# Projections of q, k and v in rounded high and low parts, in a cross-attention and routed feed-forward kernel

## The chip, the core and the metric

The kernel runs on one core of a Trainium2 chip. A core has a matrix engine (PE, whose weight loads are shown apart as PEld), a vector engine (DVE), a scalar engine (ACT), a general engine (POOL) and a queue engine (SP) that issues most DMAs. The engines run their own instruction lists in order and wait for one another by semaphores. The metric is the device time of one execution in microseconds (us); lower is better.

## What is computed

Sixteen sequences of 128 tokens, 256 features, in fp32. A LayerNorm without gain of `x` goes into a 16-head cross-attention (head depth 16) over the context, then a residual, then a second LayerNorm, a routing of the 2048 tokens to 8 experts of 256 tokens each by repeated top-k, an expert MLP (256 to 1024 to 256, tanh GELU), and a second residual.

```python
qh = _split_heads(q @ wq + bq)      # q = layernorm(x)
kh = _split_heads(k @ wk + bk)      # k = v = ctx
vh = _split_heads(v @ wv + bv)
attn = softmax(qh kh^T / sqrt(16))
x = x + (attn vh) @ wo + bo
# then: scores = norm @ centroids.T; 8 x top_k(256); routed expert MLP; scatter back
```

## The kernel before

The sequences are taken in four groups g of four (512 tokens a group). For each group the program has these pieces, by the names in the list `order`:

- **XN**: LayerNorm of the group's `x` on DVE, in seven pieces (statistics L770 and L776, an inverse root by Newton steps L742 to L754, the result `xn` L794). It takes in all of a group at once in the opening, and is spread over slots of the attention later.
- **TR**: four 128x128 transposes on PE (L1058) per half of the features, for the context (`c0`, `c1`) and for `xn` (`x0`, `x1`), into one of three rotating PSUM banks `misc`. ACT copies each half into `cT` or `xT` (L635), in fp32, and that frees the bank.
- **QK**: the projections `k0`, `k1`, `q0`, `q1` on PE (L1070), each two products of 128 rows by 512 columns in fp32 with weights `w_perm` (columns permuted once, by DVE for wk and by ACT for wq, L413). PE waits for both halves of `cT` or `xT`. Each fp32 product shows as two matmul instructions in the trace. Three bf16 parts of the result are then made: ACT the first (L651), DVE the remainder `rem` (L808), ACT the middle (L611), POOL the last (L528).
- **V**: the projection of v on PE (L1081), two pieces of four products of 256 columns each in fp32, with `wv_sb` as it was loaded; DVE adds the bias into `v_pad` (L818).
- **STACK**: 24 DMAs a group from SP, which lay the bf16 parts out as `q_st` and `k_st`.

The attention itself runs in slots, **QUAD** (t, j): scores of four heads (L1095), their maximum on DVE (L825), and, two sequences later in the list, the transposed scores (L1110), exp on ACT (L664) and the values product (L1125). `MAXT` (L1152) transposes the maxima, which SP writes into `q_st` (L478) ahead of the transposed scores. Each slot carries a few pieces of the later stages and at most one piece of XN, one of TR, QK or V and one of STACK for a group that comes later.

Every engine walks the same list `order` and executes, in this order, those pieces in which it has a part. The opening is

`XN(0), TR c0, c1, VEC, QK k0, k1, STACK, TR x0, x1, QK q0, q1, STACK, V(0), XN(1), TR c0, c1 and QK k0, k1 of group 1`,

and the slots follow. In the slots of the first two sequences stand TR x0, x1, QK q0, q1 and V of group 1. `VEC` transposes bias vectors and centroids once. After the attention come routing (DVE and PE) and the expert MLP, whose first product already runs as three products of rounded high and low parts (`HALVES`, L1234, type fp32r, one instruction each), whose second is fp32 (L1248). POOL makes `slot_iota`, a table that routing compares with (L511), at the start of the program.

Of the kernel before, what the change touches and what calls it, by code (L numbers as in the profile page):

```python
# [16 lines left out]
def xattn_routed_ffn(nc, x, ctx_in, wq, bq, wk, bk, wv, bv, wo, bo, cent, ln_g, ln_b, w1, b1, w2, b2, out):  # L17
    NB, S, D = x.shape
    NH, DH = 16, 16
    E, _, F = w1.shape  # L20
    T = NB * S
    CAP = T // E
    KC = D // P
# [29 lines left out]
    FIRST = 5  # L53
# [8 lines left out]
    with ExitStack() as ctx:  # L62
        def sb(name, shape, dt=F32):
            return ctx.enter_context(nc.sbuf_tensor(name, shape, dt))

        def sem(name):
            return ctx.enter_context(nc.semaphore(name))
# [11 lines left out]
        slot_iota = sb("slot_iota", [P, P, NB], F16)  # L79
# [5 lines left out]
        w_sb = {n: sb(f"{n}_sb", [P, KC, D]) for n in ("wv", "wo")}  # L85
        NV = E * FC + 2 * KC
        w_perm = sb("w_perm", [P, 2, KC, KC, DH, NH // KC])
        vec_rows = sb("vec_rows", [NV, P])
        cent_rows = sb("cent_rows", [E, D])
# [25 lines left out]
        for n, w in enumerate(("wq", "wk")):  # L115
# [3 lines left out]
        on = sb("on", [P, 2, D])  # L119
        onT = sb("onT", [P, 2, KC, P])  # L120
# [101 lines left out]
        first = pieces(0)  # L222
        order = (xn_pieces(0) + first[:KC] + [("VEC", 0, 0)] + first[KC:2 * KC + 1] + stack_pieces(0, 1, 0) + stack_pieces(0, 1, 1) +
                 first[2 * KC + 1:] + stack_pieces(0, 0, 0) + stack_pieces(0, 0, 1) + [("XLOAD", 2, 0), ("XLOAD", 3, 0)] + v_pieces(0) + xn_pieces(1) + pieces(1)[:FIRST])
# [25 lines left out]
        reader = {"VEC": "act", "TR": "act", "QK": "rem", "V": "dve", "MAXT": "act", "OUTT": "act", "ROWT": "act", "NORM": "dve",  # L250
# [10 lines left out]
        frees = {"act": 0, "dve": 0, "rem": 0}  # L261
# [70 lines left out]
        consts = sem("consts")  # L332
        k_ones = sem("k_ones")
# [13 lines left out]
        misc_free = {"act": sem("misc_free_act"), "dve": sem("misc_free_dve"), "rem": rem_ready}  # L347
# [72 lines left out]
        def _(sp):  # L420
# [20 lines left out]
            sp.wait_ge(consts, 8)  # L441
# [50 lines left out]
        def _(pool):  # L492
# [18 lines left out]
            pool.iota(slot_iota[:, :, :], [[1, P], [0, NB]], 0, 0, **opt).then_inc(consts, 1)  # L511
# [89 lines left out]
        def _(act):  # L601
# [26 lines left out]
            for what, i, sub in order:  # L628
                if what == "TR":
                    dst, c = {"x": xT, "c": cT}[sub[0]], int(sub[1])  # L630
# [4 lines left out]
                    act.copy(dst[:, c, :], b[:, :]).then_inc(free, 1)  # L635
                elif what == "VEC":
# [4 lines left out]
                    permute(act.copy, 0).then_inc(perm_ready["q"], 1)  # L641
# [90 lines left out]
        def _(dve):  # L732
# [300 lines left out]
        def _(pe):  # L1033
# [95 lines left out]
            for what, i, sub in order:  # L1129
# [153 lines left out]
```

## Time and profile before

| | us |
|---|---|
| median of three runs | 365.79 (365.38 to 366.41) |
| the profiled execution | 368.76 |
| its span, first to last instruction | 366.9 |
| PE busy | 301.7 (82%) |
| DVE busy | 211.9 (58%) |
| ACT busy | 167.3 (46%) |
| POOL busy | 150.1 (41%) |

The span has three stretches: an opening up to the first transposed scores at 52.7 us, the attention up to about 200 us, and routing with the experts up to the end. Of the chain of work that ended last, PE holds 61%, DMA 13%, DVE 9%. Busy shares are means over stretches with different limits, so the chain and the timelines say more than they do.

### The profile page before, as it was taken

Reading aid. Unit: us, or ns where it says so; the run is one execution under the profiler, and the core shown is the slowest. Engines: PE = TensorE matmul, PEld = TensorE weight load, DVE = VectorE, ACT = ScalarE, POOL = GpSimd, SP = SyncE. Lnnn points to the kernel's source line nnn. Section 1 sums busy time; section 2 is a strip of 40 time slices with the busy share of each in tenths; the row PEclk is TensorE's granted clock in tenths of the full one; section 3 lists DMA queues with packets and bytes.
Section 4 is the critical chain, followed back from the end, with each engine's and each line's share of the span. In section 5 each row is a group of like instructions: output and inputs, shape, how many; then the busy total and the mean of one; then the engine's idle time right before and its main releaser. Section 6 shows DMA issues by size and latency. Waiting matters only on the chain.

```text
span 366.9 us, 7190 instructions
## 1 busy us (share of the span) xinstructions
PE 301.7 (82%) x2505; PEld 232.7 (63%) x2505; DVE 211.9 (58%) x830; ACT 167.3 (46%) x351; POOL 150.1 (41%) x274
## 2 busy tenths in 40 slices
PE   2878678699997999999954223999998999999993
PEld 1444266376765587777743112979796979789892
DVE  2538476428955568787484675557676666651100
ACT  2344315356356557687745042335444453527330
POOL 6161500132325344445211413535656575757422
PEclk9999886989998999999995555699999999999999
DMA  7567955621341335401121961026262727370200
GB/s 216 168 173 208 252 129 158 232 69 51 101 136 50 94 88 151 144 30 63 41 78 74 350 234 59 0 59 229 89 230 86 257 69 272 104 234 14 88 29 29
DMA packets 36411, 47.11 MB, mean 128 GB/s; under 512 B 4684, under 2 KB 30616, under 8 KB 36248
## 3 DMA queue, kind: packets, MB, share of 16 engines
q1 hardware_dynamic: 33680, 40.32, 35.8%
q0 software_dynamic: 2048, 6.29, 5.6%
q8 instruction: 20, 0.33, 0.4%
q10 hardware_dynamic: 648, 0.05, 0.1%
q14 instruction: 15, 0.12, 0.1%
HBM read 27.57 MB, written 6.29 MB: 92 GB/s over the span
## 4 chain that ended last, share of the span: by engine, by line
PE 61%; DMA 13%; DVE 9%; issue 5%; ACT 4%; SPq 3%; POOL 2%; ACTq 1%; DVEq 0%
PE bank L1234 13%; PE bank L1248 8%; PE bank L1070 7%; DMA probs<-rows_d,idx 5%; PE bank L1125 5%; PE bank L1172 4%; PE bank L1081 3%; PE bank L1110 3%; DMA q_st<-m_rows 3%; PE bank L1095 3%; SPq L463 2%; PE bank L1209 2%; PE bank L1158 2%; PE bank L1184 2%; PE bank L1195 2%
## 5 line engine op out<-in xcount | busy, mean ns | idle before, releaser
L1234 PE MATMUL bank<-hT_hl,w_hi 128*128 128x256 f32 x256 | 53.3, 307 | 2.6 <-DVE hT_hl L1025 2.6
L825 DVE TENSOR_REDUCE mx<-bank 128x4 f32<-128x512 f32 x64 | 43.6, 685 | 18.5 <-PE bank L1095 18.5
L664 ACT ACTIVATE probs<-bank 128x512 f32<-128x512 f32 x64 | 38.2, 596 | 34.0 <-PE bank L1110 33.3
L528 POOL TENSOR_TENSOR hml<-rem,hml 128x512 bf16<-128x512 f32 x16 | 18.3, 1154 | 66.3 <-ACT hml L611 66.3
L724 ACT ACTIVATE rem<-bank,vec_cols 128x256 f32<-128x256 f32 x64 | 30.4, 475 | 32.6 <-PE bank L1234 32.6
L1234 PEld LDWEIGHTS bank<-hT_hl,w_hi 128*128 128x128 f32 x256 | 41.4, 198 | 3.8 <-DVE hT_hl L1025 2.8
L1248 PE MATMUL bank<-w_late,rem 128*128 128x256 f32 x160 | 39.1, 387 | 0.0
L1234 PE MATMUL bank<-hT_hl,w_lo 128*128 128x256 f32 x128 | 36.9, 289 | 0.0
L1248 PEld LDWEIGHTS bank<-w_late,rem 128*128 128x128 f32 x160 | 28.8, 191 | 3.0
L1125 PE MATMUL bank<-probs,v_pad 128*32 128x128 f32 x512 | 28.2, 295 | 2.2 <-ACT oT L675 2.0
L574 POOL TENSOR_TENSOR w_lo<-w_late,w_hi 128x512 fp32r<-128x512 f32 x20 | 25.1, 1283 | 11.2 <-DVE hT_hl L1025 11.2
L808 DVE SCALAR_TENSOR_TENSOR rem<-bank,qk_cols,hml 128x512 f32<-128x512 f32 x16 | 11.9, 750 | 30.5 <-ACT hml L651 15.8
L1110 PE MATMUL bank<-q_st,k_st 98*128 98x128 bf16 x256 | 26.1, 226 | 3.4 <-DMA q_st<-m_rows 3.2
L1095 PEld LDWEIGHTS bank<-k_st,q_st 96*128 96x128 bf16 x256 | 19.9, 104 | 13.3 <-issue 8.4
L954 DVE TENSOR_REDUCE cnt<-bank 128x15 f32<-128x60 f32 x49 | 10.8, 221 | 29.6 <-PE bank L1195 29.1
L1095 PE MATMUL bank<-k_st,q_st 96*128 96x128 bf16 x256 | 26.1, 228 | 2.0 <-DVE mx L825 2.0
L651 ACT ACTIVATE hml<-bank,qk_cols 128x512 bf16<-128x512 f32 x16 | 11.0, 687 | 32.5 <-PE bank L1070 32.5
L1195 PE MATMUL bank<-cmp,ones_b 128*128 128x60 bf16 x196 | 15.2, 204 | 12.8 <-DVE cmp L948 10.7
L1234 PEld LDWEIGHTS bank<-hT_hl,w_lo 128*128 128x128 f32 x128 | 25.3, 198 | 0.0
L615 ACT ACTIVATE hT_hl<-bank,vec_cols 128x256 fp32r<-128x256 f32 x16 | 8.2, 560 | 36.1 <-PE bank L1218 36.1
L1195 PEld LDWEIGHTS bank<-cmp,ones_b 128*128 128x128 bf16 x196 | 10.8, 105 | 20.2 <-DVE cmp L948 16.4
L1248 PE MATMUL bank<-w_own,rem 128*128 128x256 f32 x96 | 23.6, 388 | 0.0
(156 smaller groups left out, 651.3 us busy)
## 6 DMA issues: line engine op xcount, KB each, us to landing
w_late<-in_L_ffn_w_dram SPq DMA_DIRECT2D x10, 1024.0 KB, 7.8
k_st<-hml SPq DMA_DIRECT2D x48, 128.0 KB, 2.4
q_st<-hml SPq DMA_DIRECT2D x48, 128.0 KB, 2.4
w_own<-in_L_ffn_w_dram SPq DMA_DIRECT2D x6, 1024.0 KB, 7.8
rows_d<-rows SPq DMA_DIRECT2D x16, 256.0 KB, 2.1
c_sb<-in_ctx_dram SPq DMA_DIRECT2D x4, 512.0 KB, 4.0
x_sb<-in_x_dram SPq DMA_DIRECT2D x4, 512.0 KB, 7.3
c_sb<-in_L_ffn_b_dram SPq DMA_DIRECT2D x1, 1024.0 KB, 5.7
```

The source lines that it names most:

```text
L528: pool.tensor_tensor(hml[:, n, 2, :, c, :], halves(rem[:, n, c, :]), hml[:, n, 1, :, c, :], ALU.subtract).then_inc(l_ready, 1)
L574: pool.tensor_tensor(w1_piece(w1_lo[e % 2], c), w1_piece(w1_sb[e % NW], c), w1_piece(w1_hi[e % 2], c).bitcast(F32), ALU.subtract).then_inc ...
L664: act.activation(probs[:, n % 4, :], t_bank[n % 2][:, :], ACT.Exp, scale=SCALE).then_inc(exp_done, 1)
L724: act.activation(hid[:, f, :], bank[4 + n % 2][:, 0:CAP], ACT.Gelu_apprx_tanh, bias=vec_cols[:, n:n + 1]).then_inc(gelu_done, 1)
L825: dve.tensor_reduce(mx[:, i % 2, sub * HQ:(sub + 1) * HQ], s_bank[n % 2][:, :].rearrange("p (h k) -> p h k", h=HQ), AX.X, ALU.max).then_in ...
L1070: ins = pe.matmul(b[:, :], w_perm[:, "qk".index(n), k, c].rearrange("p d h -> p (d h)"), src[:, k, :], start=(k == 0), stop=(k == KC - 1))
L1095: ins = pe.matmul(s_bank[n % 2][:, k * P:(k + 1) * P], q_st[0:STACK, sl, h, tok:tok + P], k_st[0:STACK, sl, h, tok:tok + P], start=True, s ...
L1110: ins = pe.matmul(t_bank[n % 2][:, k * P:(k + 1) * P], k_st[0:SR, sl, h, tok:tok + P], q_st[0:SR, sl, h, tok:tok + P], start=True, stop=True)
L1125: ins = pe.matmul(a_bank[2 * DH * k:2 * DH * (k + 1), j * P:(j + 1) * P], v_pad[:, g % 2, i % GB, h, :], probs[:, n % 4, k * P:(k + 1) * P ...
L1195: ins = pe.matmul(count_bank[:, 0:NT * w], ones_b[:, :], cmp[:, :, g * w:(g + 1) * w], start=(g == 0), stop=(g == COUNT_PARTS - 1))
L1234: ins = pe.matmul(bank[4 + n % 2][:, 0:CAP], w1_hl[a][:, c, f * P:(f + 1) * P], hT_hl[:, b, c, :], start=(c == 0 and k == 0), stop=(c == K ...
L1248: ins = pe.matmul(out_bank[:, h * D:(h + 1) * D], hid[:, f, h * P:(h + 1) * P], w2_sb[e % NW][:, f, :], start=(f == 0), stop=(f == FC - 1))
```

## The change

The fp32 products of QK and V become three fp32r products each: high weight by high token, high by low, low by high. `w_perm`, `cT` and `xT` get a further axis for the two parts, `wv_hl` is new. A high part is the copy that was there, now with a rounded destination; a low part is the source minus the high part.

- ACT copies the high half of a transpose (as before); **DVE now subtracts the low half from the same bank** (`TR` in DVE's list), and the bank is free, and QK may start, only after that (`low_ready`).
- DVE subtracts the low parts of the weights: of wk ahead of everything, of wq at `VEC`, and it makes both parts of wv at a new piece `WV` ahead of V(0).
- `slot_iota` shares memory with `v_pad` and is made by POOL after the attention; `wv`, `cent_rows`, `hT` and `res` move into other buffers.

```diff
-                 first[2 * KC + 1:] + ... + [("XLOAD", 2, 0), ("XLOAD", 3, 0)] + v_pieces(0) + xn_pieces(1) + pieces(1)[:FIRST])
+                 first[2 * KC + 1:] + ... + [("XLOAD", 2, 0), ("XLOAD", 3, 0), ("WV", 0, 0)] + v_pieces(0) + xn_pieces(1) + pieces(1)[:FIRST])
...
-        reader = {"VEC": "act", "TR": "act", "QK": "rem", ...
+        reader = {"VEC": "act", "TR": "low", "QK": "rem", ...
...
+            pool.wait_ge(av_done, NQ * NB)
+            pool.iota(slot_iota, [[1, P], [0, NB]], 0, 0, **opt).then_inc(slots_ready, 1)
...
-                    act.copy(dst[:, c, :], b[:, :]).then_inc(free, 1)
+                    act.copy(dst[:, 0, c, :], b[:, :]).then_inc(high_ready, 1)
...
-            permute(dve.tensor_copy, 1).then_inc(perm_ready["k"], 1)
+            seq(permute(dve.tensor_copy, 1))
+            seq.wait()
+            permute_low(dve, 1).then_inc(perm_ready["k"], 1)
+            lows = 0
             for what, i, sub in order:
-                if what == "XN":
+                if what == "TR":
+                    dst, c = {"x": xT_hl, "c": cT_hl}[sub[0]], int(sub[1])
+                    b = full(what, i, sub)
+                    lows += 1
+                    dve.wait_ge(high_ready, lows)
+                    dve.tensor_tensor(dst[:, 1, c, :], b[:, :], dst[:, 0, c, :].bitcast(F32), ALU.subtract).then_inc(low_ready, 1)
+                elif what == "VEC":
+                    dve.wait_ge(perm_high, 1)
+                    permute_low(dve, 0).then_inc(perm_ready["q"], 1)
+                elif what == "WV":
+                    dve.wait_ge(wqkv_in["wv"], 16)
+                    seq(dve.tensor_copy(wv_hl[:, 0], w_sb["wv"]))
+                    seq.wait()
+                    dve.tensor_tensor(wv_hl[:, 1], w_sb["wv"], wv_hl[:, 0].bitcast(F32), ALU.subtract).then_inc(wv_ready, 1)
+                elif what == "XN":
...
-                pe.wait_ge(misc_free["act"], freed_at[use_no["TR", g, last]])
+                pe.wait_ge(low_ready, freed_at[use_no["TR", g, last]])
                 b = claim("QK", g, sub)
                 for k in range(KC):
-                    ins = pe.matmul(b[:, :], w_perm[:, "qk".index(n), k, c].rearrange("p d h -> p (d h)"), src[:, k, :],
-                                    start=(k == 0), stop=(k == KC - 1))
+                    for m, (w, t) in enumerate(HALVES):
+                        ins = pe.matmul(b[:, :], w_perm[:, w, "qk".index(n), k, c].rearrange("p d h -> p (d h)"), src[:, t, k, :],
+                                        start=(k == 0 and m == 0), stop=(k == KC - 1 and m == len(HALVES) - 1))
...
-                    pe.wait_ge(wqkv_in["wv"], 16)
+                    pe.wait_ge(wv_ready, 1)
...
-                        ins = pe.matmul(b[:, j * D:(j + 1) * D], cT[:, k, t0:t0 + P], w_sb["wv"][:, k, :],
-                                        start=(k == 0), stop=(k == KC - 1))
+                        for m, (t, w) in enumerate(HALVES):
+                            ins = pe.matmul(b[:, j * D:(j + 1) * D], cT_hl[:, t, k, t0:t0 + P], wv_hl[:, w, k, :],
+                                            start=(k == 0 and m == 0), stop=(k == KC - 1 and m == len(HALVES) - 1))
```

DVE's list at the end of XN(0), on to the start of XN(1), before:

```order
L754 SCALAR_TENSOR_TENSOR y<-yt,y 128x4
L794 TENSOR_SCALAR xn<-x_sb,mv,y 128x256 x4
L808 SCALAR_TENSOR_TENSOR rem<-bank,qk_cols,hml 128x512 x4
L818 TENSOR_TENSOR v_pad<-bank,bv_bc 128x32x16 x2
L770 BN_STATS bn<-x_sb 128x6 x4
```

and now:

```order
L768 SCALAR_TENSOR_TENSOR y<-yt,y 128x4
L825 TENSOR_SCALAR xn<-x_sb,mv,y 128x256 x4
L786 TENSOR_TENSOR cT_hl<-bank,cT_hl 128x512 x2
L426 TENSOR_TENSOR w_perm<-probs,w_perm 128x256 x2
L839 SCALAR_TENSOR_TENSOR rem<-bank,qk_cols,hml 128x512 x2
L786 TENSOR_TENSOR xT_hl<-bank,xT_hl 128x512 x2
L839 SCALAR_TENSOR_TENSOR rem<-bank,qk_cols,hml 128x512 x2
L792 CAST wv_hl<-probs 128x512
L794 TENSOR_TENSOR wv_hl<-probs,wv_hl 128x512
L849 TENSOR_TENSOR v_pad<-bank,bv_bc 128x32x16 x2
L801 BN_STATS bn<-x_sb 128x6 x4
```

The low parts of the first context transposes stand behind the whole of XN(0), and the parts of wv stand between the last remainder of q and the first `v_pad`.

DVE's list from the end of XN(1) into the first slots, before:

```order
L754 SCALAR_TENSOR_TENSOR y<-yt,y 128x4
L794 TENSOR_SCALAR xn<-x_sb,mv,y 128x256 x4
L808 SCALAR_TENSOR_TENSOR rem<-bank,qk_cols,hml 128x512 x2
L825 TENSOR_REDUCE mx<-bank 128x4 x3
L808 SCALAR_TENSOR_TENSOR rem<-bank,qk_cols,hml 128x512
L825 TENSOR_REDUCE mx<-bank 128x4
```

and now:

```order
L768 SCALAR_TENSOR_TENSOR y<-yt,y 128x4
L825 TENSOR_SCALAR xn<-x_sb,mv,y 128x256 x4
L786 TENSOR_TENSOR cT_hl<-bank,cT_hl 128x512 x2
L839 SCALAR_TENSOR_TENSOR rem<-bank,qk_cols,hml 128x512 x2
L856 TENSOR_REDUCE mx<-bank 128x4
L786 TENSOR_TENSOR xT_hl<-bank,xT_hl 128x512
L856 TENSOR_REDUCE mx<-bank 128x4
L786 TENSOR_TENSOR xT_hl<-bank,xT_hl 128x512
L856 TENSOR_REDUCE mx<-bank 128x4
```

The context's low parts of group 1 stand behind XN(1), and the low parts of `x` stand between the first maxima. PE's list keeps its sequence of pieces; a piece of QK goes from two to six products, a piece of V from four to twelve.

## Rows read from the trace of the kernel before

**Rows 1.** The page's slices: granted PE clock in tenths, 40 equal slices.

```profile
PEclk9999886989998999999995555699999999999999
```

**Rows 2.** Timeline of PE, the opening: start, length, line, operation, count, [idle before].

```profile
10.79 6.72 PE L1070 MATMUL bank<-cT,w_perm 128*128 128x512 f32 x8
...
20.83 3.67 PE L1070 MATMUL bank<-xT,w_perm 128*128 128x512 f32 x8 [2.44 <-ACT xT L635]
24.34 3.62 PE L1081 MATMUL bank<-wv_sb,cT 128*128 128x256 f32 x16
...
29.55 3.70 PE L1070 MATMUL bank<-cT,w_perm 128*128 128x512 f32 x8 [0.73 <-ACT cT L635]
...
52.74 0.39 PE L1110 MATMUL bank<-q_st,k_st 98*128 98x128 bf16 x4
```

**Rows 3.** Timeline of DVE, the opening.

```profile
5.15 1.44 DVE L413 COPY w_perm<-probs 128x256 f32<-128x256 f32 x2 [5.15 <-DMA probs<-in_L_xattn_wk_dram]
8.76 1.41 DVE L770 BATCH_NORM_STATS2 bn<-x_sb 128x6 f32<-128x256 f32 x4 [2.17 <-DMA x_sb<-in_x_dram]
...
13.00 1.38 DVE L794 TENSOR_SCALAR xn<-x_sb,mv,y 128x256 f32<-128x256 f32 x4
...
27.99 0.69 DVE L818 TENSOR_TENSOR v_pad<-bank,bv_bc 128x512 f32<-128x512 f32 x1 [1.03 <-PE bank L1081]
28.60 1.39 DVE L770 BATCH_NORM_STATS2 bn<-x_sb 128x6 f32<-128x256 f32 x4
...
32.83 1.38 DVE L794 TENSOR_SCALAR xn<-x_sb,mv,y 128x256 f32<-128x256 f32 x4
```

**Rows 4.** Chain of waits, opening and first slots: start, length, what.

```profile
37.21 3.64 PE bank L1070 x4
...
41.11 1.79 PE bank L1070 x4
...
46.85 2.92 PE bank L1081 x8
...
50.19 2.28 PE bank L1081 x8
...
64.57 8.65 DMA q_st<-m_rows
```

**Rows 5.** Groups of instructions: busy us, mean ns of one, idle before.

```profile
L651 ACT ACTIVATE hml<-bank,qk_cols 128x512 bf16<-128x512 f32 x16 | 11.0, 687 | 32.5 <-PE bank L1070 32.5
L808 DVE SCALAR_TENSOR_TENSOR rem<-bank,qk_cols,hml 128x512 f32<-128x512 f32 x16 | 11.9, 750 | 30.5 <-ACT hml L651 15.8 <-PE bank L1070 13.4 <-issue 1.3
L825 DVE TENSOR_REDUCE mx<-bank 128x4 f32<-128x512 f32 x64 | 43.6, 685 | 18.5 <-PE bank L1095 18.5
```

**Rows 6.** Chain of waits in the experts: products of rounded parts.

```profile
229.66 2.93 PE bank L1234 x12
...
347.62 6.06 PE bank L1234 x48
```

**Rows 7.** Stretches: PE, PEld, DVE, ACT, POOL busy (count), granted clock, DMA.

```profile
46.70:52.50 5.80, 5.80 (x25) 4.60 (x25) 3.79 (x15) 0.26 (x1) 0.00 (x0) 0.71 0.35 89
229.60:234.40 4.80, 4.74 (x25) 4.55 (x26) 1.51 (x10) 1.05 (x3) 4.71 (x4) 0.50 0.00 0
```

**Rows 8.** Chain of waits in the attention, projections of groups 2 and 3.

```profile
81.01 1.81 PE bank L1070 x4
...
91.58 1.92 PE bank L1081 x8
...
124.21 1.93 PE bank L1070 x4
...
135.89 1.73 PE bank L1081 x8
```

**Rows 9.** Group of L511, the table of slots.

```profile
L511 POOL IOTA slot_iota<- 128x2048 f16 x1 | 2.5, 2470 | 0.0
```

**Rows 10.** Timeline of POOL, the first work after the attention.

```profile
206.89 4.92 POOL L574 TENSOR_TENSOR w_lo<-w_own,w_hi 128x512 fp32r<-128x512 f32 x4 [9.40 <-DMA c_sb<-in_L_ffn_b_dram]
```

More of the change, by code:

```diff
@@ L82, in xattn_routed_ffn @@
         one32 = sb("one32", [P, 2 * NB])
-        w_sb = {n: sb(f"{n}_sb", [P, KC, D]) for n in ("wv", "wo")}
+        w_sb = {"wo": sb("wo_sb", [P, KC, D])}
+        wv_hl = sb("wv_hl", [P, 2, KC, D], F32R)
         NV = E * FC + 2 * KC
-        w_perm = sb("w_perm", [P, 2, KC, KC, DH, NH // KC])
+        w_perm = sb("w_perm", [P, 2, 2, KC, KC, DH, NH // KC], F32R)
         vec_rows = sb("vec_rows", [NV, P])
-        cent_rows = sb("cent_rows", [E, D])
         vec_cols = sb("vec_cols", [P, NV])
@@ L110, in xattn_routed_ffn @@
         v_pad = sb("v_pad", [P, 2, GB, NH, 2 * DH])
+        slot_iota = v_pad[:, 0].rearrange("p b h d -> p (b h d)")[:, 0:P * NB // 2].bitcast(F16).rearrange("p (s c) -> p s c", c=NB)
         mx = sb("mx", [P, 2, NH])
@@ L114, in xattn_routed_ffn @@
         probs = sb("probs", [P, 4, HQ * P])
-        for n, w in enumerate(("wq", "wk")):
+        for n, w in enumerate(("wq", "wk", "wv")):
             w_sb[w] = probs[:, n, :].rearrange("p (k n) -> p k n", k=KC)
@@ L119, in xattn_routed_ffn @@
         on = sb("on", [P, 2, D])
+        cent_rows = on[0:E, 0, :]
         onT = sb("onT", [P, 2, KC, P])
@@ L161, in xattn_routed_ffn @@
                 xn[:, :, :].rearrange("p b d -> p (b d)"))]
-        hT = sb("hT", [P, KC, CAP])
+        hT = onT[:, :, :, :].rearrange("p a c t -> p (a c t)").rearrange("p (c s) -> p c s", c=KC)
         HALVES = ((0, 0), (0, 1), (1, 0))
         hid = rem[:, :, :, :].rearrange("p n c t -> p (n c t)").rearrange("p (f s) -> p f s", f=FC)
-        res = sb("res", [P, 2, 2, D])
+        res = rows[:, :, :].rearrange("p e (h d) -> p e h d", h=2)
         with ExitStack() as early:
@@ L223, in xattn_routed_ffn @@
         order = (xn_pieces(0) + first[:KC] + [("VEC", 0, 0)] + first[KC:2 * KC + 1] + stack_pieces(0, 1, 0) + stack_pieces(0, 1, 1) +
-                 first[2 * KC + 1:] + stack_pieces(0, 0, 0) + stack_pieces(0, 0, 1) + [("XLOAD", 2, 0), ("XLOAD", 3, 0)] + v_pieces(0) + xn_pieces(1) + pieces(1)[:FIRST])
+                 first[2 * KC + 1:] + stack_pieces(0, 0, 0) + stack_pieces(0, 0, 1) + [("XLOAD", 2, 0), ("XLOAD", 3, 0), ("WV", 0, 0)] + v_pieces(0) + xn_pieces(1) + pieces(1)[:FIRST])
         STACK_AT = [(0, 1, 1, 0), (0, 1, 1, 1), (6, 1, 0, 0), (6, 1, 0, 1)]
@@ L247, in xattn_routed_ffn @@
         assert not ln_fill + pe_fill + dma_fill
-        reader = {"VEC": "act", "TR": "act", "QK": "rem", "V": "dve", "MAXT": "act", "OUTT": "act", "ROWT": "act", "NORM": "dve",
+        reader = {"VEC": "act", "TR": "low", "QK": "rem", "V": "dve", "MAXT": "act", "OUTT": "act", "ROWT": "act", "NORM": "dve",
                   "WO": "dve", "SCORE": "dve"}
@@ L260, in xattn_routed_ffn @@
                 use_no[what, i, sub] = len(uses) - 1
-        frees = {"act": 0, "dve": 0, "rem": 0}
+        frees = {"act": 0, "dve": 0, "rem": 0, "low": 0}
         freed_at, read_at = {}, {}
@@ L332, in xattn_routed_ffn @@
         consts = sem("consts")
+        slots_ready = sem("slots_ready")
         k_ones = sem("k_ones")
@@ L346, in xattn_routed_ffn @@
         rem_ready = sem("rem_ready")
-        misc_free = {"act": sem("misc_free_act"), "dve": sem("misc_free_dve"), "rem": rem_ready}
+        low_ready = sem("low_ready")
+        high_ready = sem("high_ready")
+        misc_free = {"act": sem("misc_free_act"), "dve": sem("misc_free_dve"), "rem": rem_ready, "low": low_ready}
+        perm_high = sem("perm_high")
+        wv_ready = sem("wv_ready")
         vec_ready = sem("vec_ready")
@@ L409, in halves, with permuted, permute_low @@
             return a.rearrange("p (w t) -> p w t", w=2)
+        def permuted(n, k):
+            return w_sb[("wq", "wk")[n]][:, k, :].rearrange("p (h c d) -> p c d h", c=KC, d=DH)
         def permute(eng_copy, n):
-            return [eng_copy(w_perm[:, n, k], w_sb[("wq", "wk")[n]][:, k, :].rearrange("p (h c d) -> p c d h", c=KC, d=DH))
+            return [eng_copy(w_perm[:, 0, n, k], permuted(n, k)) for k in range(KC)][-1]
+        def permute_low(dve, n):
+            return [dve.tensor_tensor(w_perm[:, 1, n, k], permuted(n, k), w_perm[:, 0, n, k].bitcast(F32), ALU.subtract)
                     for k in range(KC)][-1]
@@ L640, in _ @@
                     act.wait_ge(wqkv_in["wq"], 16)
-                    permute(act.copy, 0).then_inc(perm_ready["q"], 1)
+                    permute(act.copy, 0).then_inc(perm_high, 1)
                 elif what == "QK":
@@ L931, in hot @@
                         dve.wait_ge(idx_full, e)
+                    if h == 0 and e == 0:
+                        dve.wait_ge(slots_ready, 1)
                     sl = slice(h * P // HOT_PIECES, (h + 1) * P // HOT_PIECES)
@@ L1062, in project_qk @@
                 n, c = sub[0], int(sub[1])
-                src = {"q": xT, "k": cT}[n]
+                src = {"q": xT_hl, "k": cT_hl}[n]
                 if g == 0 and c == 0:
@@ L1149, in _ @@
                     if i == 0:
-                        pe.wait_ge(consts, 8)
+                        pe.wait_ge(consts, 7)
                     pe.wait_ge(mm_ready, i + 1)
```

12 lines of the change are left out of this document (5 added, 7 removed).

## The prediction

> **What bounds the kernel now.** I read the chain of waits first, then the timelines of PE and DVE over the opening, then the granted clock. PE carries the chain through most of the span, but the opening, up to the first transposed scores at 52.74 us [rows 2], is a row of dependent steps in which PE runs a projection, waits, and runs the next. What the reader is to see there: QK of the first context group starts at 10.79, V(0) follows q without a gap (20.83 + 3.67, then 24.34), and QK of group 1 starts at 29.55 after a wait of 0.73 on ACT's copy alone [rows 2]. DVE meanwhile runs LayerNorm of group 0 from 8.76 to 14.38 (13.00 + 1.38) and that of group 1 from 28.60 to 34.21 [rows 3]; nobody on PE needs DVE for the context's transposes, so these two blocks of 5.6 us lie beside PE's work. The granted clock is at the full level for much of the attention and lower in the first slots and around 190 to 235 us [rows 1]. The column is no full guide in the opening: a half of an fp32 product takes 0.84 us at 10.79 (6.72 / 8) and 0.46 at 20.83 (3.67 / 8), with the column at full level in both [rows 1, 2]; by these durations the first ran at 1.2 GHz, after PE had been mostly idle, and the second at 2.4.
>
> **The price of one product.** Only products of 256 columns of the new kind are in the trace: 48 of them in 6.06 us, 0.126 us each at the full clock, and 12 in 2.93, 0.244 each, at a granted clock of 0.50 [rows 6, 7]. For 512 columns I bound it: an fp32 half makes two passes, so a pass costs 0.226 (1.81 / 8) [rows 8]; twice the 256-column product is 0.252. I take 0.235 at full clock. At half clock the ends are 0.42 (0.84 / 2) and 0.49 (2 x 0.244); I take 0.43, nearer to the measured 512-column pass. A piece of QK then falls from 1.87 (mean of 1.81 and 1.93) to 6 x 0.235 = 1.41, a piece of V from 1.82 (1.92 and 1.73) to 12 x 0.126 = 1.51 [rows 6, 8]. So PE gains a quarter of QK and a sixth of V, and no more.
>
> The row of 256 columns shows 0.126 us for a product in a stream. The Trainium skill (TensorE: Matmul & The Clock Gate, section Back-to-back issue gap) gives columns / 2.4 GHz + 2.5 ns for the warm matmul, an estimate of 0.109 for this one and 0.216 for 512 columns; by it a piece of QK would take 1.30 and one of V 1.31, and the attention below would gain 6 x 0.11 + 4 x 0.20 = 1.5 us more. The trace is slower than the page for the product that it does show, so the row decides.
>
> **The opening, step by step.** The new work is on DVE, which stands in list order. A low part is a subtraction of 512 columns out of PSUM, nearest to `v_pad`'s 0.69 [rows 3].
> - *Low part of wk.* Two permuted copies took 1.44 from 5.15 [rows 3]; two subtractions with the same access cost 0.8 to 1.8, I take 1.5, up to about 8.1. `x` lands at 8.76 after an idle time of 2.17 [rows 3], which covers it; without that cover it would add 1.5.
> - *QK k, group 0.* The low halves of c0 and c1 stand behind XN(0): 14.38 + 2 x 0.69 = 15.8, where PE started at 10.79: +5.0. PE has been idle for about 5 us, so I take 12 products at half clock, 5.2, against 6.72. End 20.9 against 17.5: +3.4. The low part of wq comes behind and is off the path.
> - *QK q, group 0.* The way from k's end through ACT, DVE and the copies of x to q took 3.3 (17.5 to 20.83) [rows 2]; one low part more stays uncovered, 0.7. Start 24.9. 12 products at full clock, 2.8 against 3.67: end 27.7, +3.2.
> - *V(0).* It now waits for wv's parts, behind the last `rem` of q in DVE's list: ACT's 0.69, DVE's 0.75 [rows 5], a cast and a subtraction at 0.69 each (0.33 to 0.75 for the cast): 2.8, where the wait was nothing. Start 30.5; 24 x 0.126 = 3.0; end 33.5 against 27.8.
> - *QK k, group 1.* `v_pad` 0.69, then the whole XN(1), 5.6, then two low halves, 1.4: 41.2 where it was 29.55: +11.7. This is the largest term. PE is idle for over 6 us (four transposes aside), so half clock, 5.2: end 46.4 against 33.25, +13.2.
> - *The first slots.* From there to QK q of group 1 it took 4.0 (33.25 to 37.21); low halves of x0 and x1 stand in DVE's list between the maxima, and I add 0.7: 51.1. From 37.21 to 52.74 are 15.5 us, of which q took 5.4 (3.64 + 1.79) and V 5.2 (2.92 + 2.28) [rows 4], at a clock of 0.71 in V [rows 7]. At the same clock 12 x 0.235 / 0.71 = 4.0 and 24 x 0.126 / 0.71 = 4.3, the rest as it was, 4.9: 13.2. The first transposed scores then start at 64.3, **+11.6**.
>
> **The attention.** QK k of group 2 stands ahead of a wait of PE on the DMA that lands at 73.22 (64.57 + 8.65) [rows 4]; what it saves is lost there. The six other pieces of QK save 6 x 0.46 = 2.8, the four of V 4 x 0.31 = 1.3 [rows 6, 8]. Against it stand eight low halves on DVE. If all were on the path they would cost 5.5, if all were covered nothing: PE turns to QK a slot or more after the transposes, and DVE idles 18.5 us in front of the maxima because PE is not there yet [rows 5], so I take 0.8. **-3.3.**
>
> **Edits at no cost.** The table of slots takes POOL 2.47 us [rows 9], now after the attention; POOL's first expert work at 206.89 follows, to end near 214 instead of 212 [rows 10], and the first product that needs it stands at 229.66 [rows 6]. Without these 15 us of cover it would cost 2.5. Shared buffers add no wait of their own that I find: their users are a stretch apart. ACT's rounding copies are the copies that were there. Routing and experts are unchanged and only shift.
>
> **The sum.** 11.6 - 3.3 = +8.3. On the profiled execution's own 368.8 (span 366.9 and 1.9 around it) this gives 377.1. The median of the runs is 365.8, 3 us less than the profiled one, so the forecast on that scale is **374.1 us**.
>
> **The rivals.**
> - *The opening runs at full clock.* k, q and V of group 1 at full clock take 2.4, 1.2 and 1.3 less: 369.2. For it: q and V of group 0 did so after a wait of 2.44 [rows 2]. Against: the waits are now longer than any PE had there. 0.14.
> - *The clock stays low longer.* q and V of group 0 at half clock too (+2.4 and +2.9), q and V of group 1 wholly so (+1.2 and +1.6): 382. For it: 0.71 already in 46.7 to 52.5 [rows 7]. 0.10. The Trainium skill (same page, section What's actually happening) says that the throttled state is the default and activity releases it, which speaks for this one; the half-rate products at 10.79 agree [rows 2].
> - *The wait on the DMA absorbs a part.* The 8.65 us [rows 4] shrink to some 3 if the weight load ahead of that DMA has gone earlier: 374.1 - 5.7 = 368.4. Against: SP walks the same list, and what stands ahead of that load waits for slots that shift as well. 0.08.
> - *Faster.* The low halves of the context are ready when PE comes to QK, so that the two XN blocks stay beside PE's work. Then the opening keeps its shape, gains 1.5 + 0.9 + 0.4 in group 0, 0.9 for k and 2.3 for q and V of group 1, and the attention its 3.3: about 9.3, 356.5. It turns on one point: whether DVE gets to the low halves before 10.79 and 29.55. DVE's list has them behind both XN blocks, so it could only be if the time there did not matter further on. 0.04.
> - *No change,* the new waits and the shorter products cancelling: 0.02. That the change does not do what it says, fp32r products running at the price of fp32, is excluded by [rows 6] for 256 columns; for 512 its bounds stand above.
>
> **How the numbers follow.** The forecast has 0.62. The range runs from the absorbing wait at 368 to a little above the low clock at 383; it leaves out the faster case, no change and the tails. A measurement of this kernel tells about 0.3% (1.1 us) from no change. Faster 0.04, same 0.02, slower 0.94.
>
> **What would show it.** In the profile after, QK of group 0 starts at 15 to 16.5 us behind two subtractions on DVE; a gap of 2 to 3.5 us stands ahead of V(0) with DVE on wv; QK of group 1 starts near 41, released by DVE and not by ACT; the first transposed scores stand at 61 to 68; a full-clock QK piece takes 1.3 to 1.5; from there to the end the span is 2 to 4 us shorter than before. I am wrong if QK of group 1 starts before 36, or if the first transposed scores come late but the distance from there to the end shrinks by over 6 us.

## The result, and the profile after

The changed kernel takes 383.15 us (median of 4 runs, 382.44 to 384.65), the kernel before 365.59 (363.84 to 366.41): ratio 1.049, 95% interval [1.044, 1.054]. The forecast was 374.1 with a range up to 383.0. The direction and the place were as forecast, the size was more than twice the forecast 8.3 us. Ratios leave out runs that lie over 1.5% above the fastest of their kernel.

The profiled execution took 382.44 us, with a span of 380.6. The timeline of PE in the opening of the changed kernel, which answers to [rows 2] (start, length, line, operation, count, [idle before]):

```profile
15.65 5.46 PE L1104 MATMUL bank<-cT_hl,w_perm 128*128 128x512 f32 x12 [4.39 <-DVE cT_hl L786]
...
25.33 5.46 PE L1104 MATMUL bank<-xT_hl,w_perm 128*128 128x512 f32 x12 [3.31 <-DVE xT_hl L786]
35.23 4.38 PE L1116 MATMUL bank<-wv_hl,cT_hl 128*128 128x256 f32 x24 [4.45 <-DVE wv_hl L794]
...
47.12 5.16 PE L1104 MATMUL bank<-cT_hl,w_perm 128*128 128x512 f32 x12 [6.63 <-DVE cT_hl L786]
...
57.04 1.66 PE L1104 MATMUL bank<-xT_hl,w_perm 128*128 128x512 f32 x6 [2.13 <-DVE xT_hl L786]
...
70.83 0.39 PE L1145 MATMUL bank<-q_st,k_st 98*128 98x128 bf16 x4
```

Every wait ahead of a projection in these rows now ends with DVE. In [rows 2] two projections had a wait on another engine, 2.44 and 0.73, both on ACT. DVE's side, answering to [rows 3]:

```profile
12.98 1.38 DVE L825 TENSOR_SCALAR xn<-x_sb,mv,y 128x256 f32<-128x256 f32 x4
14.27 1.28 DVE L786 TENSOR_TENSOR cT_hl<-bank,cT_hl 128x512 fp32r<-128x512 f32 x2
...
32.28 1.25 DVE L792 CAST wv_hl<-probs 128x512 fp32r<-128x512 f32 x1
33.56 1.52 DVE L794 TENSOR_TENSOR wv_hl<-probs,wv_hl 128x512 fp32r<-128x512 f32 x1
...
40.26 1.40 DVE L801 BATCH_NORM_STATS2 bn<-x_sb 128x6 f32<-128x256 f32 x4
...
45.78 1.28 DVE L786 TENSOR_TENSOR cT_hl<-bank,cT_hl 128x512 fp32r<-128x512 f32 x2
```

The low halves of the context wait behind XN(0) to 14.3, and those of group 1 behind XN(1) (from 40.3) to 45.8; the parts of wv take 2.8 us, where one cast and one subtraction were priced at 1.4. POOL is at work beside them:

```profile
32.09 2.45 POOL L540 TENSOR_TENSOR hml<-rem,hml 128x512 bf16<-128x512 f32 x2 [5.08 <-ACT hml L625]
```

And the stretches of q and of V in group 0 (PE, PEld, DVE, ACT, POOL busy, granted clock, DMA), answering to [rows 7]; a granted clock of 1.00 is 2.4 GHz and 0.50 is 1.2 GHz:

```profile
25.30:30.80 5.50, 5.46 (x12) 3.79 (x12) 0.75 (x1) 0.69 (x1) 1.71 (x1) 0.50 0.77 203
35.20:39.60 4.40, 4.37 (x26) 4.40 (x27) 0.69 (x1) 0.00 (x0) 0.00 (x0) 0.67 0.76 203
```

q ran at 1.2 GHz throughout, V partly. A product of 512 columns costs 0.455 us there (5.46 / 12).

The profiled execution of before had taken 3 us over the median. A second profile of it (365.06 us, label b_again) shows where these lay. PE, opening:

```profile
9.25 0.38 PE L1044 MATMUL bank<-ident,vec_rows 68*128 68x68 f32 x1 [2.79 <-DMA cent_rows<-in_L_ffn_centroids_dram]
...
9.87 5.58 PE L1070 MATMUL bank<-cT,w_perm 128*128 128x512 f32 x8
...
35.13 1.98 PE L1070 MATMUL bank<-xT,w_perm 128*128 128x512 f32 x4 [0.62 <-ACT xT L635]
...
48.97 0.39 PE L1110 MATMUL bank<-q_st,k_st 98*128 98x128 bf16 x4
```

The row of `VEC` in the first profile, for comparison:

```profile
10.18 0.37 PE L1044 MATMUL bank<-ident,vec_rows 68*128 68x68 f32 x1 [3.77 <-DMA cent_rows<-in_L_ffn_centroids_dram]
```

In the second profile the first transposed scores stand at 48.97 instead of 52.74 [rows 2]. Of these 3.8 us, 0.9 is the DMA of the centroids, which landed earlier, so that QK k started at 9.87 instead of 10.79. The other 2.8 are PE's clock: q0 of group 1 took 1.98 instead of 3.64 [rows 4] and k of group 0 5.58 instead of 6.72, the same instructions at a higher rate. So the whole difference between two executions of one kernel stood in the opening, and three quarters of it was the clock. This table splits the profiles into opening (up to the first transposed scores), attention (from there to the first count of the routing) and the rest; the times are read from PE's timeline. The ratio is to the runs of the kernel before beside each kernel.

| kernel | median us | ratio | first transposed scores | first count | span | attention | rest |
|---|---|---|---|---|---|---|---|
| before, first profile | 365.6 | 1 | 52.74 | 204.52 | 366.9 | 151.8 | 162.4 |
| b_again | 366.9 | 1.007 | 48.97 | 200.94 | 363.2 | 152.0 | 162.3 |
| after | 383.2 | 1.049 | 70.83 | 219.42 | 380.6 | 148.6 | 161.2 |
| e1_lows_before_xn0 | 378.5 | 1.033 | 67.12 | 216.69 | 377.4 | 149.6 | 160.7 |
| e2_wv_early | 373.9 | 1.018 | 61.46 | 212.30 | 373.0 | 150.8 | 160.7 |
| e3_lows_before_xn1 | 378.4 | 1.033 | 64.72 | 216.88 | 378.2 | 152.2 | 161.3 |
| e4_all_three | 369.5 | 1.009 | 56.22 | 206.12 | 367.3 | 149.9 | 161.2 |
| e5_filler_products | 375.0 | 1.026 | 62.69 | 213.62 | 374.2 | 150.9 | 160.6 |
| e6_short_lows | 379.7 | 1.042 | 67.73 | 215.87 | 376.6 | 148.1 | 160.7 |
| e7_moves_and_filler | 364.6 | 1.000 | 51.71 | 200.23 | 362.0 | 148.5 | 161.8 |
| e8_less_filler | 365.0 | 0.998 | 50.02 | 201.99 | 363.8 | 152.0 | 161.8 |
| b_filler | 362.6 | 0.992 | 46.13 | 197.24 | 360.5 | 151.1 | 163.3 |
| e9_pool_after_wv | 384.8 | 1.042 | 71.95 | 222.27 | 383.5 | 150.3 | 161.2 |

Against b_again, the change costs 21.9 us in the opening, gains 3.4 in the attention and 1.1 in the rest: 17.4, near the difference of the medians, 17.6. The gains given below are differences to the 383.15 of the change. The kernel before stood at 365.6 beside the change and at 366.0 to 367.5 beside the other kernels, so each gain is good to about 2 us.

### The profile page after: what moved, and what is told of

The parts are those of the page before. It is cut to its first block, busy times and chain, and to the rows that moved or that the text cites. A ratio compares the mean times of both kernels' runs of the same rounds, so it can differ in the third digit from the quotient of the medians.

```text
span 380.6 us, 7357 instructions
## 1 busy us (share of the span) xinstructions
PE 297.7 (78%) x2569; PEld 241.7 (64%) x2569; DVE 225.3 (59%) x852; ACT 167.0 (44%) x351; POOL 150.4 (40%) x274
## 4 chain that ended last, share of the span: by engine, by line
PE 51%; DVE 11%; DMA 10%; issue 5%; ACT 3%; POOL 2%; SPq 2%; ACTq 0%; DVEq 0%
PE bank L1269 12%; PE bank L1283 8%; PE bank L1160 4%; DMA probs<-rows_d,idx 4%; PE bank L1104 4%; DMA q_st<-m_rows 3%; PE bank L1207 3%; PE bank L1145 3%; PE bank L1116 2%; PE bank L1230 2%; PE bank L1130 2%; PE bank L1244 2%; DVE cmp L981 2%; DMA xn<-rows_d,idx 2%; PE bank L1219 2%
## 5 line engine op out<-in xcount | busy, mean ns | idle before, releaser
L1104 PE MATMUL bank<-cT_hl,w_perm 128*128 128x512 f32 x48 | 17.2, 518 | 11.9 <-DVE cT_hl L786 11.0
L1130 PEld LDWEIGHTS bank<-k_st,q_st 96*128 96x128 bf16 x256 | 18.5, 105 | 9.2 <-issue 4.1
```

Of the source, the lines that this page charges most:

```text
L1104: ins = pe.matmul(b[:, :], w_perm[:, w, "qk".index(n), k, c].rearrange("p d h -> p (d h)"), src[:, t, k, :], start=(k == 0 and m == 0), st ...
L1130: ins = pe.matmul(s_bank[n % 2][:, k * P:(k + 1) * P], q_st[0:STACK, sl, h, tok:tok + P], k_st[0:STACK, sl, h, tok:tok + P], start=True, s ...
```

## The experiments

Theory L: the loss is made by where DVE's new pieces stand in its list. Theory C: it is made by PE's clock in the opening, whatever the order. The first four kernels move pieces of the list `order` and nothing else; PE's own list stays as it is in the change.

**e1_lows_before_xn0.**

```diff
-        order = (xn_pieces(0) + first[:KC] + [("VEC", 0, 0)] + ...
+        order = (first[:KC] + xn_pieces(0) + [("VEC", 0, 0)] + ...
```

> Only the place of two DVE pieces in the list changes: the low halves of the first context group (TR c0, c1 of group 0) stand ahead of XN(0) instead of behind it; PE's list is unchanged. Theory L (the loss is made by where DVE's new pieces stand in its list): DVE does both low halves in its idle time between 7.2 and 8.7 us, QK of group 0 starts near 11.2 instead of 15.65, behind VEC as before the change, and everything later moves by 4 to 4.5 us: about 378.8 us. Theory C (the loss is mostly PE at half clock in the opening, whatever the order): QK k, QK q and V still run at half clock and PE only waits elsewhere; under 1.5 us of gain, 382 or more.

Measured 378.5 us (376.6 to 381.1), 4.6 less than the change.

```profile
11.58 4.84 PE L1104 MATMUL bank<-cT_hl,w_perm 128*128 128x512 f32 x12
...
20.64 2.99 PE L1104 MATMUL bank<-xT_hl,w_perm 128*128 128x512 f32 x12 [3.34 <-DVE xT_hl L786]
...
28.08 5.09 PE L1116 MATMUL bank<-wv_hl,cT_hl 128*128 128x256 f32 x24 [4.45 <-DVE wv_hl L794]
```

QK of group 0 starts 4.1 us earlier, and no wait stands ahead of it. The row shows something else too: q now takes 2.99, the full rate, after a wait of the same 3.3 us as in the change, and V takes 5.09, at a granted clock of 0.55. So the length of the wait ahead does not by itself tell at which rate the products behind it run. The gain is as L had it.

**e2_wv_early.**

```diff
-        ... + [("VEC", 0, 0)] + ... + [("XLOAD", 2, 0), ("XLOAD", 3, 0), ("WV", 0, 0)] + v_pieces(0) + ...
+        ... + [("VEC", 0, 0), ("WV", 0, 0)] + ... + [("XLOAD", 2, 0), ("XLOAD", 3, 0)] + v_pieces(0) + ...
```

> Only the place of WV (cast and subtraction of wv's parts on DVE) changes: behind VEC, where DVE idled 2.8 us, instead of ahead of V(0). Theory L: the gap of 4.45 us ahead of V(0) is gone, V(0) starts at about 30.8, and the cast and subtraction take about 1.4 us together instead of 2.8, as POOL is not at work beside them; about 379 us. Theory C: the gap goes, but V(0) runs wholly at half clock (24 products at 0.21 to 0.24 us, 5.1 to 5.8 instead of 4.4): at most 3 us of gain, 380.5 or more.

Measured 373.9 us (371.1 to 379.8), 9.3 less, twice what L expected of it. Ratio to before 1.018 [1.010, 1.025].

```profile
25.49 4.47 PE L1104 MATMUL bank<-xT_hl,w_perm 128*128 128x512 f32 x12 [3.02 <-DVE xT_hl L786]
29.80 2.98 PE L1116 MATMUL bank<-wv_hl,cT_hl 128*128 128x256 f32 x24
...
50.52 1.66 PE L1104 MATMUL bank<-xT_hl,w_perm 128*128 128x512 f32 x6 [2.12 <-DVE xT_hl L786]
52.23 1.64 PE L1104 MATMUL bank<-xT_hl,w_perm 128*128 128x512 f32 x6
```

The gap of 4.45 is gone, and V, now right behind q, runs at the full rate (2.98 for 4.38): 5.9 us, the wait and the clock of what stood behind it. The other 3.5 of the 9.4 us by which the first transposed scores came earlier are clock too, but that the move brought them is not shown. q of group 0, which stands ahead of V, took 4.47 for 5.46, and q and V of group 1 took 3.3 each for 4.6 each, though k ahead of them waited 6.63 us as in the change. C's expectation for this kernel, V wholly at half clock, did not come true.

**e3_lows_before_xn1.**

```diff
-                 ... + v_pieces(0) + xn_pieces(1) + pieces(1)[:FIRST])
+                 ... + v_pieces(0) + pieces(1)[:KC] + xn_pieces(1) + pieces(1)[KC:FIRST])
```

> Only the low halves of the context of group 1 (TR c0, c1) stand ahead of XN(1) on DVE instead of behind it. Theory L: QK k of group 1 starts near 42 instead of 47.1; its remainder then waits for XN(1) on DVE, so QK q of group 1 gains a little less, 4 to 5 us: about 378.6. Theory C: 381.5 or more, as QK k, q and V of group 1 stay at half clock.

Measured 378.4 us (378.1 to 380.1), 4.8 less.

```profile
41.96 3.06 PE L1104 MATMUL bank<-cT_hl,w_perm 128*128 128x512 f32 x12 [1.63 <-DVE cT_hl L786]
```

QK k of group 1 starts at 41.96 for 47.12 and runs at the full rate, after a wait of 1.63 for 6.63.

**e4_all_three.** The three edits together.

> All three moves together. Theory L: the opening gets back its old shape; first transposed scores at 53 to 57 us instead of 70.8, and the time is 366 to 370 us, the sum of the three single gains (13 us) or a little more, as shorter waits leave PE at full clock. With the shorter attention (3.3 us by the forecast) it could come to within 1% of the kernel before. Theory C: 375 or more.

Measured 369.5 us (368.5 to 371.1), 13.6 less than the change; ratio to before 1.009 [1.003, 1.014]. L is confirmed: 13.6 of the 17.6 us come back by moving three groups of DVE's pieces. The single gains add up to 18.7; the clock in the opening differed from kernel to kernel (e2), so that they aren't exactly additive.

**e5_filler_products.** The order of the change, and PE kept at work in its waits.

```diff
+            def warm_pe(n):
+                for _ in range(n):
+                    pe.matmul(a_bank[:, 0:P], ident[:, :], ident[:, :], start=True, stop=True)
...
+                if c == 0:
+                    warm_pe({(0, "k"): 10, (0, "q"): 8, (1, "k"): 20, (1, "q"): 4}.get((g, n), 0))
...
+                    warm_pe(14)
                     pe.wait_ge(wv_ready, 1)
```

> The changed kernel with filler products on PE in the waits of the opening (identity by identity, 128 columns, into a bank that nobody reads there): 10 ahead of QK k and 8 ahead of QK q of group 0, 14 ahead of V(0), 20 and 4 ahead of QK k and q of group 1. The order of DVE is as in the change. Question: how much of the 6.5 us by which the first transposed scores (70.8) came later than forecast (64.3) is PE's clock. Clock theory: with PE not left idle, QK q (5.5), V(0) (4.4), QK k (5.2), QK q (4.6) and V (4.6) fall to about 3.0 to 3.3 each; first transposed scores near 62 to 64, time about 375. Rival (the length of those pieces is the price of the products and not the clock): no gain, 382 or more, and up to 386 if the filler is in the way.

Measured 375.0 us (374.1 to 376.1), 8.2 less than the change, as the clock theory had it. Ratio to before 1.026 [1.018, 1.034].

```profile
15.62 3.07 PE L1110 MATMUL bank<-cT_hl,w_perm 128*128 128x512 f32 x12 [0.86 <-DVE cT_hl L786]
...
22.86 3.03 PE L1110 MATMUL bank<-xT_hl,w_perm 128*128 128x512 f32 x12 [1.45 <-DVE xT_hl L786]
...
30.25 3.08 PE L1123 MATMUL bank<-wv_hl,cT_hl 128*128 128x256 f32 x24 [1.24 <-DVE wv_hl L794]
```

The same twelve products take 3.0 instead of 5.46, though nothing but the work of PE ahead of them is different, and V 3.08 instead of 4.38; QK k starts at 15.62, as in the change, since DVE has not moved. For q the granted clock is 1.00 here and 0.50 in the change. For k of group 0 it reads 1.00 in both, so that there the rate is read from the durations alone. q of group 1 fell to 3.3 as well; k and V of group 1, expected at 3.0 to 3.3, stayed at 4.62 and 4.74. So of the loss some 8 us are the clock and the rest is waiting: C is the second half of the cause and not a rival of L. With the waits filled, the low rate is gone in four of the six pieces; so the waits bring it, though not each time (e1).

**e6_short_lows.**

```diff
+                    w = GT if i < 2 else 8
-                    dve.tensor_tensor(dst[:, 1, c, :], b[:, :], dst[:, 0, c, :].bitcast(F32), ALU.subtract).then_inc(low_ready, 1)
+                    dve.tensor_tensor(dst[:, 1, c, 0:w], b[:, 0:w], dst[:, 0, c, 0:w].bitcast(F32), ALU.subtract).then_inc(low_ready, 1)
```

> The changed kernel, but the low halves of groups 2 and 3 are subtracted over 8 columns of 512 (the rest of the low half is left as it was, so a part of the computation is left out). It prices the eight low halves in the attention. Forecast's theory (nearly all covered): 0 to 1 us less, 382 to 383. Rival (DVE's subtractions are on the path): 3 to 5 us less, 378 to 380.

Measured 379.7 us (378.3 to 382.3), 3.4 less: by the time alone, the rival; but the ratio to before, 1.042 [1.032, 1.052], overlaps that of the change, 1.049 [1.044, 1.054]. The profile says more. Of the 4.0 us between the two spans, 3.1 stand in the opening (67.73 for 70.83), where the edit does nothing, 0.5 in the attention (148.1 for 148.6) and 0.5 in the rest. As the attention of the changed kernels scatters from 148.1 to 152.2, these lengths do not price the low halves. PE's waits ahead of QK in the attention do. In the change:

```profile
97.01 1.63 PE L1104 MATMUL bank<-xT_hl,w_perm 128*128 128x512 f32 x6 [0.92 <-DVE on L880]
...
124.82 1.63 PE L1104 MATMUL bank<-cT_hl,w_perm 128*128 128x512 f32 x6 [0.71 <-DVE on L880]
...
137.55 1.62 PE L1104 MATMUL bank<-xT_hl,w_perm 128*128 128x512 f32 x6 [0.57 <-DVE on L880]
```

And in e6:

```profile
94.94 1.63 PE L1105 MATMUL bank<-xT_hl,w_perm 128*128 128x512 f32 x6 [0.40 <-DVE on L881]
...
121.76 1.63 PE L1105 MATMUL bank<-cT_hl,w_perm 128*128 128x512 f32 x6 [0.72 <-DVE on L881]
```

The waits for `on`, which DVE makes behind the low halves in its list, come to 2.20 us in the change, 1.12 here, 1.8 to 2.2 in the other changed kernels and 0.73 in the kernel before. So the low halves cost PE about 1.1 us of waits in the attention, and not 3 to 5. A time without its profile would have settled this wrongly.

**e7_moves_and_filler.** e4's order with filler: 8 ahead of VEC, 10 ahead of QK q of group 0, 4 and 7 ahead of QK k and q of group 1, 10 ahead of the first MAXT, by the same helper.

> The kernel with all three moves and filler products: 8 ahead of VEC, 10 ahead of QK q of group 0, 4 and 7 ahead of QK k and q of group 1, 10 ahead of MAXT of the first sequence. Clock theory: QK k and q of group 0 (4.4 each), QK q and V of group 1 (5.5 and 5.8) fall to 3.0 to 3.3 each; first transposed scores near 49 to 51 instead of 56.2; time 362 to 365, below the kernel before. Rival (the clock does not follow the filler): 368 to 371.

Median 364.6 us (362.9 to 368.4) against 367.5 of before beside it, but the ratio is 1.000 [0.996, 1.005]: no difference that the runs tell. The kernel before against itself in the same batch gave 366.9 and a ratio of 1.007 [1.002, 1.011], so half a per cent is within what this comparison scatters by. In the profile q and k of group 0 take 3.00 and 3.06, q and V of group 1 3.3 and 3.4, as the clock theory had it; the first transposed scores stand at 51.71 (49 to 51 expected). The expectation of 362 to 365 held for the median, "below the kernel before" did not hold.

**b_again.** The kernel before, without an edit.

> The kernel before, once more, for a second profile of it: the first profiled execution took 368.8 us, 3 us over the median, so terms read from it may be off by that much. Expected: 364 to 367, with the difference to the first profile in stretches where the granted clock differs.

Its profile is shown in the section on the result.

**e8_less_filler** and **b_filler.** e7 with 4 instead of 10 ahead of QK q of group 0; and the kernel before with 8 ahead of VEC, 4 ahead of QK q of group 0 and 10 ahead of the first MAXT.

> The kernel with the three moves and filler products, with 4 instead of 10 filler products ahead of QK q of group 0: there QK q started at 22.5 us with no wait, while its operands were ready at 20.6. Clock theory: 4 products fill half of that wait and leave QK q and V(0) at full clock; QK q starts near 20.7, first transposed scores near 50, 362 to 363. Rival: the shorter filler lets the clock fall, QK q takes 4.4 again and the gain is lost, 364 to 366.

> The kernel before the change, with filler products in its own waits (8 ahead of VEC, 4 ahead of QK q of group 0, 10 ahead of MAXT of the first sequence). It tells whether the filler's gain belongs to the change. Clock theory: QK k of group 0 (5.6 to 6.7) falls to 3.7 and V of group 1 (5.2) to 3.6, first transposed scores near 46 instead of 49 to 53, 362 to 364: the best of the change and the best without it then differ by less than 1%. Rival (the filler helps only where the change made waits): 365 to 368.

e8: 365.0 us (363.3 to 368.4), ratio 0.998 [0.994, 1.003]. QK q starts 2.5 us earlier than in e7 and keeps the full rate, as the clock theory had it, and the first transposed scores stand at 50.02, as expected; the time is not lower (362 to 363 expected). The attention took 152.0 in the profiled run, 3.5 more than in e7's; why is not shown.

```profile
17.31 1.06 PE L1085 MATMUL bank<-ident 128*128 128x128 f32 x8
20.00 3.03 PE L1111 MATMUL bank<-xT_hl,w_perm 128*128 128x512 f32 x12 [1.64 <-DVE xT_hl L786]
```

b_filler: 362.6 us (361.5 to 364.1), ratio 0.992 [0.989, 0.995], the lowest of all.

```profile
6.16 3.28 PE L1052 MATMUL bank<-ident 128*128 128x128 f32 x16
...
10.67 3.70 PE L1077 MATMUL bank<-cT,w_perm 128*128 128x512 f32 x8
...
41.84 1.99 PE L1088 MATMUL bank<-wv_sb,cT 128*128 128x256 f32 x8
43.90 1.95 PE L1088 MATMUL bank<-wv_sb,cT 128*128 128x256 f32 x8
```

The fp32 products of k of group 0 take 3.70 instead of 6.72 (5.58 in b_again), those of V of group 1 3.9 instead of 5.2 [rows 2, 4]. The filler's gain does not belong to the change: the best order of the change that was tried is not measurably below the kernel before, and with filler on both sides the fp32 products are ahead by about 2 us. Its last stretch (163.3) is 1 us longer than before's: at 337.11 PE waits 1.69 us for the gathered rows of the last expert, where b_again has no wait. Why they came later was not tested.

**e9_pool_after_wv.**

```diff
                     n, c = "qk".index(sub[0]), int(sub[1])
+                    if (i, n) == (0, 0):
+                        pool.wait_ge(wv_ready, 1)
                     pool.wait_ge(m_ready, nth(i, sub) + 1)
```

> The changed kernel, but POOL makes the last parts of q of group 0 only after DVE has made the parts of wv (a wait of POOL on wv_ready). In the change the two work at the same time, 32.1 to 34.5 us, and cast and subtraction took 1.25 and 1.52 us; where WV was moved they took 0.42 and 0.69. Theory (POOL's work beside DVE slows it): 0.42 and 0.69 here too, the wait ahead of V(0) 2.8 instead of 4.45, 1.7 us less in all, about 381.5. Rival (the place in the list, with cold operands or another stall, makes them long): 1.25 and 1.52 again, no gain.

DVE, then POOL:

```profile
32.03 0.42 DVE L794 CAST wv_hl<-probs 128x512 fp32r<-128x512 f32 x1
32.48 0.69 DVE L796 TENSOR_TENSOR wv_hl<-probs,wv_hl 128x512 fp32r<-128x512 f32 x1
```

```profile
33.25 2.28 POOL L542 TENSOR_TENSOR hml<-rem,hml 128x512 bf16<-128x512 f32 x2 [6.48 <-DVE wv_hl L796]
```

The theory holds for the two instructions: 0.42 and 0.69 (0.41 and 0.69 in e2), and the wait ahead of V(0) is 2.78. In the change, POOL's subtraction ran beside them and they took 1.25 and 1.52. The time is 384.8 us (381.0 to 386.7), not lower, and the ratio to before, 1.042 [1.033, 1.051], overlaps that of the change: q and V of group 1 ran at half rate in the profiled run (2.93 and 2.80, 2.93 and 2.91), and the first transposed scores stand at 71.95. So the gain of 1.7 us is shown for the wait, and not for the time of the kernel; it is smaller than what the clock moves from run to run.

## Why the prediction was wrong

The cause and the places were forecast; the size failed. By the prediction's steps, with what the profile after shows:

| step | forecast | measured |
|---|---|---|
| low part of wk | covered, 1.5 | covered, 1.10 |
| QK k, group 0, start and length | 15.8, 5.2 | 15.65, 5.46 |
| QK q, group 0, start and length | 24.9, 2.8 | 25.33, **5.46** |
| wait ahead of V(0) | 2.8 | **4.45** |
| V(0), length | 3.0 | **4.38** |
| QK k, group 1, start and length | 41.2, 5.2 | 47.12, 5.16 |
| QK q, group 1, start | 51.1 | 57.04 |
| from there to the transposed scores | 13.2 | 13.8 |
| first transposed scores | 64.3 | 70.83 |
| attention, against the first profile | -3.3 | -3.2 |
| routing and experts | 0 | -1.2 |

- **The step that failed first is "QK q, group 0": "12 products at full clock, 2.8 against 3.67".** They ran at 1.2 GHz (granted clock 0.50) and took 5.46; V(0) behind them ran at 0.67 of the full clock and took 4.38. Together that is 4.0 of the 6.5 us by which the opening missed. The prediction had taken half clock for k, since "PE has been idle for about 5 us", and full clock for q without a reason at that step; its first rival names one, that the kernel before kept it after a wait of 2.44 [rows 2]. The wait here was 3.31. In the five kernels without filler in which k starts near 15.7 (the change, e2, e3, e6, e9), q took 5.46, 4.47, 4.47, 4.19 and 5.46, never the 3.0 of the full rate; only in e1, with k moved, did a wait of 3.34 end in it. e5 shows that it is the clock and not the price of the products.
- **The rival "the clock stays low longer"** had 0.10 and 382. Its chance was too small, but it came true only in part: V of group 0 was not wholly at half clock, and q and V of group 1 took 4.6 each where it had 5.2 and 5.9. Of the 8.1 us that it added, 4.9 came; that its 382 lies so near is luck, as the next two points made up the difference.
- **The wait ahead of V(0)**: 2.8 is what e9 shows (2.78) once POOL is out of the way, 4.45 with POOL beside it. The prediction priced DVE's two instructions without asking what POOL does then. The Trainium skill (SBUF — State Buffer, section SBUF: two separate sides) says that VectorE, in a two-port mode or with two SBUF inputs, and GpSimd share a pair of ports by an exclusive lock. e9 agrees, with 1.11 us for the two instructions against 2.77; it shows the slowdown, and not that a lock makes it.
- **The scale.** The sum was made on the profiled 368.8 and then set 3 us lower, to the median. Those 3 us stood in the opening (52.74 against 48.97 in b_again), mostly as clock. The opening is the very stretch that the change makes anew, so they were not to be taken off again. With the opening, the scale, the attention and the rest put right, 374.1 + 6.5 + 3.0 + 0.1 - 1.2 = 382.5, the profiled execution of after (382.44).
- **Right:** both low halves behind XN, the largest term, came at 15.65 and, from V's end on, after 7.5 us (39.61 to 47.12) where 7.7 was forecast; e1, e3 and e4 show the cause. The low halves in the attention cost about 1.1 us of PE's waits (e6; 0.8 forecast), and the table of slots, at 221.5 to 224.0, delays nothing: DVE first reads it at 231.45, right behind its own work.
- **Partly luck:** the gain of the attention came out at 3.2 against the forecast 3.3, but over the changed kernels it spreads from -0.4 to +3.6 against 151.8, and its terms were off, as the next point shows.
- **The price of a product** was 0.235 at full clock, between bounds of 0.226 and 0.252. In the kernel before, a piece of QK in the attention starts at 80.86, and the next instruction at 82.66:

```profile
80.86 1.96 PE L1070 MATMUL bank<-xT,w_perm 128*128 128x512 f32 x4
82.66 0.39 PE L1095 MATMUL bank<-k_st,q_st 96*128 96x128 bf16 x4
```

In the change one starts at 83.20, and the next instruction at 84.70:

```profile
83.20 1.66 PE L1104 MATMUL bank<-cT_hl,w_perm 128*128 128x512 f32 x6
84.70 0.40 PE L1130 MATMUL bank<-k_st,q_st 96*128 96x128 bf16 x4
```

That is 0.250 each, twice the 0.126 of 256 columns: the upper bound. From start to start a piece of QK saves 0.30 (1.80 against 1.50) instead of the 0.46 forecast, and a piece of V 0.27 (1.78 against 1.51, the same way) instead of 0.31. With 1.1 for the low halves the attention would gain 6 x 0.30 + 4 x 0.27 - 1.1 = 1.8, by this estimate from the rows. The estimate worked out from the Trainium skill (TensorE: Matmul & The Clock Gate, section Back-to-back issue gap), 0.216 for 512 columns, was further off than the 0.235.
- **"Faster" and "no change"** are excluded as mechanisms by the starts of QK; the absorbing wait on the DMA did not occur, PE still waits 2.38 us for `q_st` at 89.90. Of the signs named, the gap ahead of V(0), the start of QK of group 1 and the first transposed scores lay outside what was said, all on the late side, and from there to the end the span shrank by 4.4 us where 2 to 4 were named.
- **Open:** the rest of the span is about 1.2 us shorter after the change in nearly all kernels (160.6 to 161.8 against 162.3). Some 0.8 of it lies ahead of the first expert: its transposes start 21.2 us after the first count in both profiles of before and 20.4 in every changed kernel, but 20.4 in b_filler too, so this part is not made by the change. What makes it, and the remainder, was not tested.

## What to carry to other kernels

When a change gives an engine that walks a common list a new piece, look up what stands ahead of that piece in this engine's own list; the engine that used to do the step could be free while the new one is in the middle of a block that nobody waited for. Put such a piece into the idle time of the engine, ahead of the block: three moves gave back 13.6 of 17.6 us here. Price a new wait on PE twice, once as the wait and once as the lower clock of what follows it, and price a vector instruction by what POOL does beside it.

## What was not expected of the hardware

- After a wait of PE the products behind it can take nearly twice as long, and not in the same way each time: behind waits of 3.0 to 3.3 us, twelve 512-column products took 5.46, 4.47 and 2.99 us in three kernels whose code there is the same. With filler products ahead, 3.03.
- The same holds for the kernel before: its opening varied by 3.8 us between two profiles, 2.8 of them by the clock, and 22 filler products in the waits made it 0.8% faster.
- At the full clock an fp32r product takes 0.250 us for 512 columns and 0.126 for 256, and each of the two instructions of an fp32 product takes 0.45 for 512: three fp32r products cost 0.75, one fp32 product 0.90, a sixth less and not a quarter.
- A cast and a subtraction on DVE took 1.25 and 1.52 us beside a POOL subtraction, and 0.42 and 0.69 without it.
